# Linear attention in front of two local attention layers: half of the causal products on other engines, double buffers, a new order

## What was changed

In phase A, two of the four products with the causal mask leave VectorE: ScalarE copies the scores from their bank to `sm`, and GpSimd multiplies there in place. The minimum ahead of the exponential goes from VectorE to ScalarE (as a Relu of the negated input). `phi`, `vpad`, `t0`, `azT` and `qphiT` get two copies each, and the input tiles `xin` get eight buffers in place of four. The modulation rows of both rounds are loaded at the start, into `vring` and `kring`, in place of one load at the start of each round. The order of the steps on each engine and the banks of phase A are new, with a deepest stage of 5 in place of 4. Semaphores of the chained steps of the statistics are merged, with the same waits, in phase L too.

```diff
+COPIED = 2
 ORDER_A = {
-    "SP": [(1, "a_modulation"), (0, "a_load"), (3, "a_keep_x1"), (4, "a_store")],
-    "PE": [(3, "a_number"), (2, "a_turn_q"), (1, "a_project_v"), (2, "a_sum"), (3, "a_out"), (2, "a_score"), (0, "a_turn_z"),
-           (1, "a_cum"), (0, "a_project")],
-    "ACT": [(3, "a_keep_o"), (1, "a_exp"), (2, "a_keep_q"), (0, "a_affine"), (1, "a_keep_kphi"), (1, "a_keep_cum")],
-    "DVE": [(4, "a_stats2"), (2, "a_queries"), (1, "a_bias"), (2, "a_value"), (4, "a_norm2"), (0, "a_stats"), (2, "a_state"),
-           (1, "a_phi"), (3, "a_gate"), (0, "a_norm"), (2, "a_mask0"), (2, "a_mask3"), (2, "a_mask1"), (1, "a_prod"),
-           (2, "a_mask2")],
-    "POOL": [(4, "a_root2"), (3, "a_add_state"), (0, "a_root"), (2, "a_pre"), (3, "a_x1"), (4, "a_mod")],
+    "SP": [(0, "a_modulation"), (0, "a_load"), (4, "a_keep_x1"), (5, "a_store")],
+    "PE": [(2, "a_project_v"), (1, "a_project"), (2, "a_turn_q"), (3, "a_number"), (2, "a_sum"), (2, "a_score"), (3, "a_out"),
+           (0, "a_turn_z"), (1, "a_cum")],
+    "ACT": [(2, "a_keep_kphi"), (2, "a_keep_cum"), (2, "a_keep_q"), (3, "a_keep_o"), (1, "a_exp"), (2, "a_copy0"),
+           (2, "a_copy1"), (0, "a_affine")],
+    "DVE": [(2, "a_prod"), (2, "a_queries"), (4, "a_stats2"), (2, "a_value"), (0, "a_stats"), (1, "a_bias"), (4, "a_norm2"),
+           (0, "a_norm"), (2, "a_state"), (1, "a_phi"), (2, "a_mask2"), (2, "a_mask3"), (3, "a_gate")],
+    "POOL": [(4, "a_x1"), (5, "a_mod"), (4, "a_root2"), (0, "a_root"), (3, "a_add_state"), (0, "a_pre"), (2, "a_mask0"),
+           (2, "a_mask1")],
 }
...
-        phi = carve(4096, 2, D)
-        kphiT, qphiT, oaT = carve(4608, KC, P), carve(4864, KC, P), carve(5120, KC, P)
-        t0, prod, qn = carve(5376, KC, P), carve(5632, AH, AD), carve(5888, AH, AD)
-        xin = [LATE[k % 2][:, k // 2] for k in range(4)]
+        kphiT, oaT = carve(4096, KC, P), carve(4352, KC, P)
+        t0 = [carve(4608 + D * k, KC, P) for k in range(2)]
+        prod, qn = carve(5120, AH, AD), carve(5376, AH, AD)
+        vpad = [carve(5632, AH // 2, 2, 2 * AD), carve(3072, AH // 2, 2, 2 * AD)]
+        phi = LATE
+        azT = [zT, xT]
+        qphiT = XSS
+        xin = X
...
             def a_modulation(tile):
-                if tile.opens:
-                    after(sp, done["a_mod"], tile, back=STREAMS)
-                    b = STREAMS * (tile.least // (TILES * STREAMS)) + tile.seq
-                    sp.dma_start(vring[tile.seq].rearrange("p b n -> p (b n)"), broadcast(mod_dram[b:b + 1, 2 * D:6 * D])).then_inc(mod_loaded[tile.seq], 16)
+                if tile.least == tile.most and tile.least < B:
+                    b, ring = tile.least, (vring, kring)[tile.least // STREAMS][tile.seq]
+                    rows = ring.rearrange("p b n -> p (b n)") if b < STREAMS else ring.rearrange("p a b t -> p (a b t)")
+                    sp.dma_start(rows, broadcast(mod_dram[b:b + 1, 2 * D:6 * D])).then_inc(mod_loaded[b], 16)
...
             def a_exp(tile):
+                after(act, done["a_bias"], tile)
+                after(act, done["a_phi"], tile, back=1)
+                nc.scalar.activation(below, qkb, ACT.Relu, scale=-1.0).then_inc(done["a_below"], 1)
                 after(act, done["a_below"], tile)
-                after(act, done["a_phi"], tile, back=1)
-                nc.scalar.activation(ex, below, ACT.Exp).then_inc(done["a_exp"], 1)
+                nc.scalar.activation(below, below, ACT.Exp, scale=-1.0).then_inc(done["a_exp"], 1)
...
+            def a_copy(g, tile):
+                after(act, filled["sc3"], tile)
+                after(act, filled["num"], tile, back=1)
+                copy(sm[:, g].rearrange("p c e t -> p (c e t)"), held(tile, f"sc{g}")[:]).then_inc(done["a_copy"], 1)
...
                 V.tensor_tensor(qkb.rearrange("p h d -> p (h d)"), held(tile, "aqk")[:], BA[:, 0:2 * D], ALU.add).then_inc(done["a_bias"], 1)
-                after(dve, done["a_bias"], tile)
-                after(dve, done["a_exp"], tile, back=1)
-                V.tensor_scalar(below, qkb, 0.0, None, ALU.min).then_inc(done["a_below"], 1)
...
+            def a_mask(g, tile):
+                rank = [step for _, step in ORDER_A["ACT"] if step.startswith("a_copy")].index(f"a_copy{g}")
+                after(pool, done["a_copy"], tile, per=COPIED, ahead=rank + 1 - COPIED)
+                ins = G.tensor_tensor(sm[:, g].rearrange("p c e t -> p (c e) t"), sm[:, g].rearrange("p c e t -> p (c e) t"),
+                                      CAUSAL[:].unsqueeze(1).to_broadcast((P, 2 * KC, P)), ALU.mult)
+                if f"a_mask{g}" == latest(ORDER_A["POOL"], [f"a_mask{k}" for k in range(COPIED)]):
+                    ins.then_inc(done["a_mask_pool"], 1)
```

More of the change, by code:

```diff
@@ L79 @@
 BANK_A = {
[L80 to L82 removed]
+    "av": "20410305", "aqk": "63752641", "aq": "41031020", "num": "26475375", "kv": "63752641", "sc0": "04103752",
+    "sc1": "75264263", "sc2": "16375374", "sc3": "20410105", "awo": "10314204", "az": "16375265", "kphi": "75264763",
+    "cum": "16375224",
 }
@@ L248, in adaln_block @@
         X = several(U, "X", [P, D])
-        XS = several(4, "XS", [P, P])
+        XSS = several(2, "XS", [P, KC, P])
+        XS = [XSS[k // 2][:, k % 2] for k in range(4)]
         LATE = several(2, "LATE", [P, 2, D])
@@ L321, in adaln_block, with modulation, modulation_ready, values @@
         zeros = shared[0:2 * B, 17 * D:18 * D]
-        def values():
-            return vpad.rearrange("p g e (f d) -> p g (e f) d", d=AD)[:, :, 0:4:3]
+        def modulation(tile):
+            opening = tile.least // (TILES * STREAMS)
+            rows = vring[tile.seq].rearrange("p b (k n) -> p (b k) n", n=D) if opening == 0 else (
+                kring[tile.seq].rearrange("p (k a) b t -> p k (a b t)", a=1))
+            return opening, rows
+        def modulation_ready(eng, tile):
+            eng.wait_ge(mod_loaded[modulation(tile)[0] * STREAMS + tile.seq], 16)
+        def values(tile):
+            return vpad[tile.s % 2].rearrange("p g e (f d) -> p g (e f) d", d=AD)[:, :, 0:4:3]
         def heads_of(p):
@@ L349, in claim @@
             assert all(b[0] == phase and b[2] == old and (n - b[1] == back) for n, b in before.items())
+            per = COPIED if DRAINED_BY[old] == "a_copy" else 1
             if phase == tile.phase:
-                after(pe, done[DRAINED_BY[old]], tile, back)
+                after(pe, done[DRAINED_BY[old]], tile, back, per)
             else:
-                pe.wait_ge(done[DRAINED_BY[old]], number + 1)
+                pe.wait_ge(done[DRAINED_BY[old]], (number + 1) * per)
         def first_use(eng, tile):
@@ L546, in a_project @@
                 after(pe, done["a_affine"], tile)
-                project(tile, "aqk", [azT[:, c] for c in range(KC)], [WA[:, c, 0:2 * D] for c in range(KC)], 2 * D)
+                project(tile, "aqk", [azT[tile.s % 2][:, c] for c in range(KC)], [WA[:, c, 0:2 * D] for c in range(KC)], 2 * D)
             def a_project_v(tile):
                 after(pe, done["a_affine"], tile)
-                project(tile, "av", [azT[:, c] for c in range(KC)], [WA[:, c, 2 * D:] for c in range(KC)], D)
+                project(tile, "av", [azT[tile.s % 2][:, c] for c in range(KC)], [WA[:, c, 2 * D:] for c in range(KC)], D)
             def a_cum(tile):
@@ L558, in a_cum @@
                 acc = held(tile, "cum")[:, 0:D]
-                nc.tensor.matmul(acc, CAUSAL[:], phi[:, 1], start=True, stop=tile.opens)
+                nc.tensor.matmul(acc, CAUSAL[:], phi[tile.s % 2][:, 1], start=True, stop=tile.opens)
                 if not tile.opens:
@@ L562, in a_cum @@
                     nc.tensor.matmul(acc, IDENT[:, P - 1:P].to_broadcast((P, P)), cum[tile.seq][:], start=False, stop=True)
-                turn(tile, "kphi", halves(phi[:, 1])).then_inc(filled["cum"], 1)
+                turn(tile, "kphi", halves(phi[tile.s % 2][:, 1])).then_inc(filled["cum"], 1)
             def a_turn_q(tile):
@@ L589, in a_number @@
                     for c in range(KC):
-                        nc.tensor.matmul(acc[:, c * P:(c + 1) * P], state[tile.seq][:, c], qphiT[:, c],
+                        nc.tensor.matmul(acc[:, c * P:(c + 1) * P], state[tile.seq][:, c], qphiT[tile.s % 2][:, c],
                                          start=(c == 0), stop=False, skip_group_check=True)
                 after(pe, done["a_mask"], tile)
+                after(pe, done["a_mask_pool"], tile)
                 for c in range(KC):
@@ L621, in turn_x @@
             def turn_x(tile):
-                after(pe, loaded[tile.seq], tile, back=tile.s % STREAMS + 1 - STREAMS, per=8, ahead=16 * USES)
+                after(pe, loaded[tile.seq], tile, back=tile.s % STREAMS + 1 - STREAMS, per=8)
                 turn(tile, "x", [X[tile.s][:, 0:P], XS[tile.s % 4][:]]).then_inc(filled["x"], 1)
@@ L757, in a_affine @@
                 after(act, filled["az"], tile)
-                after(act, filled[last_project_a], tile, back=1)
```

(90 more changed lines are left out.)

43 lines of the change are left out of this document (21 added, 22 removed).

## The program it belongs to

```
x, mod = inputs;  sa, ca, ga, sb, cb, gb = six rows of 256 for each sequence
h = layernorm(x) * scale + shift                 # modulation rows
q, k = elu(h Wq' + bq) + 1, elu(h Wk' + bk) + 1
v = h Wv' + bv
# for each head, over time t (causal)
kv += k_t v_t' ;  ksum += k_t
out_t = (q_t kv) / (q_t ksum + 1e-6)
x1 = x + gate * (out Wo' + bo)
h2 = layernorm(x1) * scale2 + shift2             # goes into the two layers
```

## Baseline

| | before |
|---|---|
| median of 3 runs | 3536.23 us (3531.52 to 3536.46) |
| profiled execution | 3535.33 us, span 3533.5 us |
| TensorE busy | 3315.0 us (94%) |
| VectorE busy | 2394.9 us (68%) |
| ScalarE busy | 2013.4 us (57%) |
| GpSimd busy | 1941.5 us (55%) |

### Profiler output for the unedited kernel

One profiled execution on the slowest core, in us unless ns is written; L12 is line 12 of the kernel. 1 busy time (PEld: TensorE's weight loads), 2 busy tenths in 40 slices (PEclk: granted clock), 3 DMA queues, 4 the chain that ended last, 5 costly groups with the idle time before them and its releaser, 6 DMA issues.

```text
span 3533.5 us, 79684 instructions
## 1 busy us (share of the span) xinstructions
PE 3315.0 (94%) x24412; PEld 2580.8 (73%) x24412; DVE 2394.9 (68%) x8045; ACT 2013.4 (57%) x5054; POOL 1941.5 (55%) x1996
## 2 busy tenths in 40 slices
PE   3888888869999999999999999999999999999998
PEld 1555565548777877777787778877778777878777
DVE  3888998846666666666666666666666666666664
ACT  1333333336666666666666666666666666666664
POOL 0544544445555555555555555666666666666664
PEclk7999999989999999999999999999999999999999
DMA  6111211100000000000000001111111111111111
GB/s 196 40 41 39 63 40 41 36 21 23 25 22 23 22 24 23 22 23 22 23 24 25 22 22 31 34 35 35 34 35 36 36 37 35 34 35 34 36 34 29
DMA packets 152910, 124.74 MB, mean 35 GB/s; under 512 B 22564, under 2 KB 148888, under 8 KB 152224
## 3 DMA queue, kind: packets, MB, share of 16 engines
q1 hardware_dynamic: 146352, 110.67, 10.3%
q10 hardware_dynamic: 6128, 8.86, 0.8%
HBM read 77.44 MB, written 42.02 MB: 34 GB/s over the span
## 4 chain that ended last, share of the span: by engine, by line
PE 89%; DVE 4%; issue 3%; POOL 1%; ACTq 1%; DMA 1%; DVEq 0%; ACT 0%; SPq 0%; POOLq 0%
PE bank L516 31%; PE bank L689 18%; PE bank L523 12%; PE bank L697 10%; PE bank L649 7%; PE bank L669 7%; DVE shared L989 3%; PE bank L579 2%; PE bank L596 2%; PE bank L607 1%; ACTq L726 1%; DVE shared L970 1%; PE bank L590 1%; POOL rnorm L1212 0%; DMA LATE<-in_x 0%
## 5 line engine op out<-in xcount | busy, mean ns | idle before, releaser
L1225 POOL TENSOR_TENSOR shared<-shared,share_of 128x512 f32<-128x512 f32 x512 | 522.0, 1041 | 1008.0 <-DVE share_of L1087 1008.0
L712 ACT ACTIVATE shared<-bank 128x512 f32<-128x512 f32 (+1 forms) x576 | 302.7, 526 | 706.1 <-PE bank L523 352.8
L516 PE MATMUL bank<-WQKV,xT 128*128 128x512 f32 x1536 | 703.1, 594 | 1.0 <-ACT xT L712 1.0
L689 PEld LDWEIGHTS bank<-zT,W 128*128 128x128 f32 x5632 | 648.9, 192 | 61.0 <-issue 59.8
L689 PE MATMUL bank<-zT,W 128*128 128x128 f32 x5632 | 649.6, 275 | 0.9 <-ACT zT L853 0.9
L833 ACT ACTIVATE shared<-shared,negmax 128x256 f32<-128x256 f32 x1024 | 505.9, 496 | 1.6
L516 PEld LDWEIGHTS bank<-WQKV,xT 128*128 128x128 f32 x1536 | 282.5, 191 | 254.6 <-issue 246.4
L1212 POOL TENSOR_TENSOR rnorm<-clamped,HALF 128x8 f32<-128x8 f32 x256 | 421.1, 1645 | 75.9 <-DVE clamped L1060 63.2
L1078 DVE CUSTOM_DVE_ANT_0 shared<-bank,MASK 128x256 f32<-128x256 f32 x1024 | 375.5, 421 | 68.0 <-issue 68.0
L523 PE MATMUL bank<-IDENT,shared 128*128 128x128 f32 x2304 | 318.3, 274 | 8.9 <-DVE shared L983 5.6
L1075 DVE MEMSET spare<- 128x1 f32 x512 | 30.2, 59 | 416.3 <-PE bank L649 411.2
(11 more groups left out here) (122 smaller groups left out, 5875.3 us busy)
## 6 DMA issues: line engine op xcount, KB each, us to landing
X<-xl_rows SPq DMA_DIRECT2D x128, 128.0 KB, 2.2
LATE<-in_x SPq DMA_DIRECT2D x64, 128.0 KB, 2.1
x_tiles<-ax SPq DMA_DIRECT2D x64, 128.0 KB, 1.7
xl_rows<-axl SPq DMA_DIRECT2D x64, 128.0 KB, 1.7
XS<-xl_rows SPq DMA_DIRECT2D x128, 64.0 KB, 2.0
xm_rows<-X SPq DMA_DIRECT2D x128, 64.0 KB, 1.6
xs<-xm_rows SPq DMA_DIRECT2D x128, 64.0 KB, 1.8
xl_rows<-X SPq DMA_DIRECT2D x64, 128.0 KB, 1.7
```

The lines of the kernel that those rows point to most:

```text
L516: mm = nc.tensor.matmul(held(tile, key)[:, 0:cols], lhsT[c], rhs[c], start=(c == 0), stop=(c == len(lhsT) - 1))
L689: mm = nc.tensor.matmul(held(tile, key)[:, k * P:(k + 1) * P], W1[:, tile.l, c, at:at + P], zT[:, c], start=(c == 0), stop=(c == KC - 1))
L712: return nc.scalar.activation(dst, src, ACT.Copy)
L1225: G.tensor_tensor(probs, probs, share_of[:, h:h + 3:2].unsqueeze(2).to_broadcast((P, 2, 2 * WINDOW)), ALU.mult).then_inc(done[f"share{b}"], 1)
```

## On the chip

The kernel now needs 1.7% less time.

The kernel after takes 3475.93 us (3471.80 to 3479.84) against 3536.05 us (3531.52 to 3536.46), the four runs of each together: 60 us less, a ratio of 0.9833 with a 95% interval of 0.9821 to 0.9846. The profiled execution has a span of 3475.8 us.

The account below looks back on a forecast made before the run. VectorE was taken to bound the linear attention phase, TensorE right behind. At 8.7 us per tile, 1.4 us on each of 64 tiles saves 90 us, less 5 for filling and draining: net 85, so 3451 us, range 3436 to 3478.

Parts of the forecast that it names:

- VectorE was the bound and TensorE stood right behind it: Linear attention phase: VectorE busy 269 of 300 us, TensorE 248; TensorE works 8.5 us per tile without a pause.
- The loads of the others: Per tile in the linear attention phase: ScalarE from 3.4 to 5.2 us, GpSimd from 4.9 to 7.4 or so.
- the second copies loosen the order enough: Linear attention phase: second copies let the tile fall from about 10.1 us to 8.5 to 8.9.
- which leaves 7.3 and some 0.5 of small gaps: VectorE per tile, linear attention phase: two products and the minimum take away 1.7 of 9 us, leaving 7.3 plus gaps.
- the 5 us of filling and draining: Linear attention phase: one more stage of depth costs a shorter slot; filling and draining give back perhaps 5 us.
- the strongest way to end slower: GpSimd between VectorE's statistics and TensorE's numerator keeps 3.5 us idle: tile 10.7, loss 38, kernel 3574 us; slower: chance 0.03.

## Looking back

### Why the prediction was right, and where it missed

**Right: VectorE was the bound and TensorE stood right behind it.** Before, TensorE waited 1.57 us per tile for VectorE's causal products, and it had 8.5 us of work per tile. When the addition of 1e-6 to the denominator was left out, one instruction of VectorE, the kernel took 3441.5 us with TensorE busy 98% of the time at 8.5 us per tile. The loads of the others were nearly as forecast: ScalarE came to 5.3 us per tile (116.55/200 of 9.13) against 5.2, GpSimd to 7.5 against 7.4, though each of its products took 1.50 us and not the 1.27 that was taken as the most.

**Right: the direction and nearly the size.** The forecast was 3451 us, with a range of 3436 to 3478, and the measurement is 3475.9 us: near the upper end of the range. The gain is 60 us where 85 were forecast. The main cause of the gain is that two causal products left VectorE in an order that could use the room. VectorE went from 9.0 us per tile to 190.22/200 of 9.13, 8.7 us, and from 90% busy to 95%, so the tile went from 10.2 to 9.13 us. In the new order the offload was worth 80 us (3556.4 to 3475.9). Neither half does it alone. With the offload put into the old order and buffers the kernel took 3543.2 us: VectorE was down to 8.2 us per tile, but the tile stayed at 10.5 because TensorE waited for the normalized input. With the new order and buffers and all four products on VectorE it took 3556.4 us, with VectorE at 9.5 us per tile. Both are above the 3535 us of the kernel before measured beside them, and together they give 3475.9. The prediction said in half a sentence that the second copies loosen the order enough, and put the whole gain down to VectorE's lost instructions; both were needed. Which part of the new arrangement, the order, the second copies, the eight input buffers or the minimum on ScalarE, makes the room wasn't taken apart. In both runs the moved steps were put into a given order by hand, and other placements weren't tried; for the second one VectorE's 9.5 us per tile is a floor for any of them that keeps these instruction lengths.

**Wrong: "which leaves 7.3 and some 0.5 of small gaps".** This is the term that was mis-sized: what VectorE still needs per tile after it has given up two causal products and the minimum. VectorE needs 8.7 us per tile, not 7.3, because four instructions became longer in the new order: the addition of 1e-6 to the denominator from 175 to 710 ns, phi from 694 to 1088, the second normalization from 568 to 878, the scaled queries from 455 to 594, 1.37 us per tile in all. So the tile fell by 1.07 us and not by 1.4, and 64 tiles gave 68 us and not 90: 22 of the 25 us by which the forecast missed. In the trace the addition starts 0.03 us after a GpSimd instruction and ends 0.04 us after that one's end. With only its result moved from SBUF to PSUM it took 178 ns inside the same GpSimd instruction, and the kernel took 3452.2 us, 24 us less. That shows what the bound of the kernel after is: VectorE, lengthened by waits for GpSimd. For the addition the wait is shown by that run. For phi, the normalization and the queries no run moved the operands, but the traces hold the same instruction with and without a GpSimd one beside it. Two tiles of the kernel after:

```profile
304.16 0.94 DVE L1050 TENSOR_SCALAR axl<-ax,a_meanvar,a_rstd 128x256 f32<-128x256 f32 x1
304.22 0.73 POOL L1208 TENSOR_TENSOR state<-shared,state 128x256 f32<-128x256 f32 x1
...
349.49 0.41 DVE L1050 TENSOR_SCALAR axl<-ax,a_meanvar,a_rstd 128x256 f32<-128x256 f32 x1
...
349.90 0.72 POOL L1208 TENSOR_TENSOR state<-shared,state 128x256 f32<-128x256 f32 x1
```

The normalization takes 0.94 us where GpSimd's state sum starts inside it, and 0.41 us where that sum starts only at its end. From 200 to 620 us it took 404 to 406 ns in the five tiles without an overlap and 824 to 945 ns in the 41 with one; the scaled queries took 424 or 425 ns in the four without and 607 to 614 in the 42 with one. Phi never runs alone in that trace; with all four products back on VectorE it took 691 to 693 ns in the four tiles without an overlap, against a mean of 947. The normalization's 568 ns of before had some of this in it already: 402 or 403 ns in the four tiles without an overlap there.

The Trainium skill has this under "SBUF — State Buffer", section "Who interferes with whom": VectorE and GpSimd share a pair of SBUF ports, a VectorE instruction in a two-port mode contends with GpSimd for them, and one with two SBUF inputs contends with a GpSimd instruction that reads SBUF; whichever comes first holds the pair for its whole length and the other is blocked. The trace agrees, with 710 ns for a 128x16 addition and 1088 ns for phi, whose two inputs lie in SBUF; and the reduction, which the same section exempts, kept its 420 ns in every run. The page "VectorE: DVE Perf Modes", section "Why PSUM operands drop a tier", says that the two-port mode needs SBUF operands; by it a result in PSUM takes the addition out of the contest, and the 178 ns of that run agree. No row shows which mode an instruction ran in.

**The first explanation of the miss was wrong as well.** I took the lengthening for a price of the offload. With all four products back on VectorE in the new order, GpSimd was busy only 189 of 400 us, and the four instructions were still 0.91 us per tile longer than before; with GpSimd's products left out the kernel gained only 11 us, and phi and the normalization stayed at 1086 and 888 ns. What counts is which instruction starts beside which, and the order decides that: in the trace of the kernel before, GpSimd's residual sum and its two modulation products (from 309.00 to 311.27 us) run mostly beside causal products that read a bank (from 309.39 on).

**Wrong size: the 5 us of filling and draining.** The prediction took them off for one more stage of depth; the start and the rest of the kernel took 10. ScalarE's first work on a tile, behind its weight loads, begins later; the first row is from the timeline of the kernel after, the second from that of the kernel before:

```profile
62.87 0.81 ACT L779 ACTIVATE zT<-bank,modT 128x128 f32<-128x128 f32 x2 [54.51 <-issue]
```

```profile
57.49 0.81 ACT L760 ACTIVATE zT<-bank,modT 128x128 f32<-128x128 f32 x2 [49.19 <-issue]
```

That is 5.4 us lost at the start, where the kernel after issues more modulation rows and input tiles beside the weights. In the runs that keep the new loads the same row stands at 60.5 to 63.3 us, and with the old loads and the offload alone at 58.6. That these loads are the reason is argued, not shown. The layers' first projection marks the end of the phase in each, again after and then before:

```profile
666.43 8.28 PE L534 MATMUL bank<-WQKV,xT 128*128 128x512 f32 x12 [0.53 <-ACT xT L731]
```

```profile
728.97 7.27 PE L516 MATMUL bank<-WQKV,xT 128*128 128x512 f32 x12 [0.53 <-ACT xT L712]
```

Phase A with its start is 62.5 us shorter: 64 tiles by (10.2 - 9.13), 68 us, less the 5.4 at the start. What follows took 3475.8 - 666.4 = 2809.4 us against 3533.5 - 729.0 = 2804.5, 5 us more with the same work (the two profiled spans differ by 57.7 us, the medians by 60). In the profiles of the other kernels this rest lies between 2804 and 2815 us; what moves it stays open.

**Right: the strongest way to end slower didn't come.** The prediction feared that GpSimd would keep 3.5 us of idle time per tile between VectorE's statistics and TensorE's numerator. It fell from 5.2 us per tile ((300 - 146.7)/300 of 10.2) to 1.6 ((200 - 165.25)/200 of 9.13), and no wait of TensorE for its products is among those of the kernel after. The sum of that way was off: 7.4 of work and 3.5 idle make 10.9 us per tile and a loss of some 51 us, not 10.7 and 38.

### What to carry to other kernels

When work goes from VectorE to GpSimd or the order beside GpSimd is changed, don't carry VectorE's instruction lengths over from the old trace: element-wise ones whose operands all lie in SBUF (here an addition, phi, the normalizations and a product) can each grow by several hundred ns beside a GpSimd instruction, while those that read or write PSUM kept theirs to within some 20 ns in every run, and so did the reduction and the input statistics (about 420 ns each), though they work in SBUF. After such a change compare mean lengths shape by shape; an unchanged shape that takes four times as long is the first place to look, and where there is room a small result can go to PSUM. And test an offload and a new order apart as well as together: here each alone was a little slower than the kernel before, and together they gave 60 us.

### What the runs showed of the hardware

An addition on 128x16 elements took 710 ns on average next to GpSimd and 178 ns when only its destination was moved to PSUM. A small instruction pays as much for meeting GpSimd as a large one: 535 ns more here, against 394 for phi on 128x512. The wait is counted as busy time: VectorE was busy 95% of the time in the kernel after, with 1.37 us per tile of lengthening in it. GpSimd pays too: its 128x512 product took 1270 ns with the offload put into the old order and 1496 ns in the new one, 2.96 us for a pair that started inside phi.
